# Differential attention between two routed feed-forward stages: the coefficient moves into a third transposed score pass, and the causal masks of the transposed passes move to GpSimd

## What was changed

- E2 times C is no longer a product on GpSimd. C's natural logarithm is taken on ScalarE, cut into three bf16 parts on GpSimd, turned, stored and loaded as three more rows of the stacked operand; a third transposed pass on TensorE gives score + log C, which ScalarE exponentiates into a buffer of its own (`E2C`). VectorE takes the greater of E1 and `E2C`.
- In the transposed passes TensorE adds no mask. GpSimd zeroes the diagonal blocks of E1, E2 and `E2C` with selects (8 + 6 a quad); TensorE's sums and VectorE's greater wait for them.
- The split of the maxima into bf16 parts moves from VectorE to GpSimd.
- E1 keeps three buffers, E2 has two, `E2C` four of 1024 elements. The stack has five slots instead of three, loaded ten steps ahead; the constant rows of all slots are written in the setup.

```diff
-E_SLOTS = 3
-STACKS = 3
-
-UNITS = [(0, 0, 2), (0, 2, 4), (1, 0, 2), (1, 2, 4), (2, 0, 4), (3, 0, 4)]
+E1_SLOTS, E2_SLOTS, T_SLOTS = 3, 2, 4
+STACKS = 5
+
+UNITS = [(0, [0]), (0, [1]), (1, [0]), (1, [1]), (2, [0, 1]), (3, [0, 1])]
 
 SUMS_AFTER = {1: [(0, 0)], 3: [(0, 1)], 5: [(1, 0)], 7: [(1, 1)], 8: [(2, 0)], 9: [(2, 1)], 10: [(3, 0), (3, 1)]}
 
 
 TURN_MAX, SCORES_T, SUM_LAG = 12, 15, 2
 SUMS_DONE = SCORES_T + SLOTS - 1 + SUM_LAG
-COPY_SUMS, BACK, COEF, TURN_COEF = SUMS_DONE + 1, SUMS_DONE + 2, SUMS_DONE + 3, SUMS_DONE + 4
...
+COPY_SUMS, BACK, COEF, LOG, TURN_LOG = [SUMS_DONE + k for k in (1, 2, 3, 4, 6)]
+T_AT = [36, 37, 39, 40, 42, 43]
+U_AT = [t + 1 for t in T_AT]
 USUM_AT = [41, 42, 44, 45]
+LOAD_AHEAD = 10
...
-                    for m in range(2):
-                        row = 64 * par + ROWS + 3 * m
-                        src = onesb if t == 1 + m else zerob
+                    for m in range(3):
+                        row = 64 * par + ROWS + PARTS * m
+                        src = onesb if (m > 0) == (t == 2) else zerob
                         for sl in range(STACKS):
-                            sp.dma_start(stack[row:row + 3, sl, t, :, :].rearrange("r h (k n) -> r (h k) n", n=P),
-                                         src[0:3, :].rearrange("r (a n) -> r a n", a=1).to_broadcast([3, 2 * BPB, P])).then_inc(aux_in, 16)
+                            sp.dma_start(stack[row:row + PARTS, sl, t, :, :].rearrange("r h (k n) -> r (h k) n", n=P),
+                                         src[0:PARTS, :].rearrange("r (a n) -> r a n", a=1).to_broadcast([PARTS, 2 * BPB, P])).then_inc(aux_in, 16)
...
-                        mask_pe(pe, ot[par][:, 0:len(items_t) * Wt].rearrange("p (m c) -> p m c", c=Wt)[:, :, 0:P],
-                                maskTb, len(items_t))
...
-                                            stack[r, slt, 0, h, j * P:SEQ], start=False, stop=True, skip_group_check=True)
+                                            stack[r, slt, 0, h, j * P:SEQ], start=True, stop=True)
...
+            def scaled_pe(pe, n, k):
+
+                j, hs = UNITS[k]
+                W = J_WIDTH[j]
+                o = [None, None]
+                for par in range(2):
+                    o[par] = empty(pe, "t", n, k, par)
+                if k == 0:
+                    pe.wait_ge(l_in[n % 2], 2 * 16 * (n // 2 + 1))
+                for m, h in enumerate(hs):
+                    for par in range(2):
+                        r = slice(64 * par, 64 * par + ROWS + 3 * PARTS)
+                        ins = pe.matmul(o[par][:, m * W:(m + 1) * W], stack[r, n % STACKS, 2, h, j * P:(j + 1) * P],
+                                        stack[r, n % STACKS, 0, h, j * P:SEQ], start=True, stop=True)
+                        if m == len(hs) - 1:
+                            ins.then_inc(job_p, 1)
...
-                taken(pe, "exp", n, s, 1)
+                pe.wait_ge(cut_p, 2 * BPB * n + GROUPS_BY[s])
...
-                    pe.wait_ge(c_d, n + 1)
-                    pe.transpose(empty(pe, "coef", n)[0:4 * BPB, 0:P], C[:, n % 3].rearrange("p a i -> p (a i)"), ident[:]).then_inc(job_p, 1)
+                    pe.wait_ge(lp_p, n + 1)
+                    pe.matmul(empty(pe, "log", n)[0:48, 0:P], LP[:, n % 2, :], identb[:], start=True, stop=True).then_inc(job_p, 1)
...
+                if s == 2 and n >= E2_SLOTS:
+                    a_.wait_ge(sums_p, n - E2_SLOTS + 1)
...
+            def scaled_act(a, n, k):
+                j, hs = UNITS[k]
+                cols = len(hs) * J_WIDTH[j]
+                u = n * len(UNITS) + k
+                if u >= T_SLOTS:
+                    a.wait_ge(u_d, u - T_SLOTS + 1)
+                for par in range(2):
+                    o = filled(a, "t", n, k, par)
+                    a.activation(E2C[:, u % T_SLOTS, par * cols:(par + 1) * cols], o[:, 0:cols], ACT.Exp).then_inc(job_a, 1)
...
+                    a.activation(LC[:, n % 2, :], C[:, n % 3].rearrange("p a i -> p (a i)"), ACT.Ln).then_inc(log_a, 1)
...
-            def split_dve(v, n):
...
             def greater_dve(v, n, k):
-                v.wait_ge(t_p, n * len(UNITS) + k + 1)
-                v.tensor_tensor(unit(n, 0, k), unit(n, 0, k), unit(n, 1, k), ALU.max).then_inc(u_d, 1)
+                j, hs = UNITS[k]
+                W, u = J_WIDTH[j], n * len(UNITS) + k
+                v.wait_ge(cutc_p, u + 1)
+                e1 = exps(0, n)[:, J_AT[j]:J_AT[j] + 4 * W].rearrange("p (b c) -> p b c", b=2)[:, :, hs[0] * W:(hs[-1] + 1) * W]
+                e2c = E2C[:, u % T_SLOTS, 0:2 * len(hs) * W].rearrange("p (b c) -> p b c", b=2)
+                v.tensor_tensor(e1, e1, e2c, ALU.max).then_inc(u_d, 1)
...
-            def scaled_pool(pool, n, k):
-                j, lo, hi = UNITS[k]
-                if k == 0:
-                    pool.wait_ge(c_in, 16 * (n + 1))
-                pool.tensor_tensor(unit(n, 1, k), unit(n, 1, k), cb[:, lo:hi, j * P:SEQ], ALU.mult).then_inc(t_p, 1)
+            def cut_pool(pool, e):
+
+                return pool.affine_select(out=e, in_=e, compare_op=ALU.is_ge, fill=0.0, base=0,
+                                          pattern=[[0, 4], [1, P]], channel_multiplier=-1)
+
+            def cut_sums_pool(pool, n, s):
+                taken(pool, "exp", n, s, 1)
+                for j, st in SUMS_AFTER[s]:
+                    W = J_WIDTH[j]
+                    e = exps(st, n)[:, J_AT[j]:J_AT[j] + 4 * W].rearrange("p (a c) -> p a c", c=W)[:, :, 0:P]
+                    cut_pool(pool, e).then_inc(cut_p, 1)
+
+            def cut_scaled_pool(pool, n, k):
+                j, hs = UNITS[k]
+                u, m = n * len(UNITS) + k, 2 * len(hs)
+                taken(pool, "t", n, k, 1)
+                e = E2C[:, u % T_SLOTS, 0:m * J_WIDTH[j]].rearrange("p (a c) -> p a c", a=m)[:, :, 0:P]
+                pool.affine_select(out=e, in_=e, compare_op=ALU.is_ge, fill=0.0, base=0, pattern=[[0, m], [1, P]],
+                                   channel_multiplier=-1).then_inc(cutc_p, 1)
...
+            def split_pool(pool, n):
...
+            def log_pool(pool, n):
+
+                lp = LP[:, n % 2].rearrange("p (x k y) -> p x k y", x=2, k=PARTS)
+                lc = LC[:, n % 2].rearrange("p (x y) -> p x y", x=2)
+                rl = RL[:].rearrange("p (x y) -> p x y", x=2)
+                pool.wait_ge(log_a, n + 1)
+                if n >= 1:
+                    pool.wait_ge(lp_p, n)
+                if n >= 2:
+                    done(pool, "log", n - 2)
+                pool.tensor_copy(lp[:, :, 0, :], lc).then_inc(lsplit_p, 1)
+                pool.wait_ge(lsplit_p, 3 * n + 1)
+                pool.tensor_tensor(rl, lc, lp[:, :, 0, :], ALU.subtract).then_inc(lsplit_p, 1)
+                pool.wait_ge(lsplit_p, 3 * n + 2)
+                pool.tensor_copy(lp[:, :, 1, :], rl).then_inc(lsplit_p, 1)
+                pool.wait_ge(lsplit_p, 3 * n + 3)
+                pool.tensor_tensor(lp[:, :, 2, :], rl, lp[:, :, 1, :], ALU.subtract).then_inc(lp_p, 1)
...
+                if cut_at(g):
+                    cut_sums_pool(pool, *cut_at(g))
+                if scaled_at(g):
+                    cut_scaled_pool(pool, *scaled_at(g))
+                n = quad_at(g, SLOTS)
+                if n is not None:
+                    split_pool(pool, n)
+                n = quad_at(g, LOG + 1)
+                if n is not None:
+                    log_pool(pool, n)
...
-            def coef_sp(sp, n):
-                taken(sp, "coef", n)
-                sp.dma_start(CD[n % 2].rearrange("(r q) -> r q", q=P), cT[:, n % 2, :]).then_inc(cd_out, 16)
-                sp.wait_ge(cd_out, 16 * (n + 1))
-                if n >= 1:
-                    sp.wait_ge(t_p, len(UNITS) * n)
-                sp.dma_start(cb[:].rearrange("p a q -> p (a q)"), CD[n % 2:n % 2 + 1, :].to_broadcast([P, 4 * SEQ])).then_inc(c_in, 16)
+            def log_sp(sp, n):
+                taken(sp, "log", n)
+                sp.dma_start(LD[n % 2].rearrange("b r (x q) -> (b r x) q", q=P), lT[:, n % 2, :]).then_inc(ld_out, 16)
+                sp.wait_ge(ld_out, 16 * (n + 1))
+                for par in range(2):
+                    row = 64 * par + ROWS + 2 * PARTS
+                    sp.dma_start(stack[row:row + PARTS, n % STACKS, 0, :, :].rearrange("r h n -> r (h n)"),
+                                 LD[n % 2, par]).then_inc(l_in[n % 2], 16)
...
-                sp.wait_ge(aux_in, 16 * 8 * STACKS)
-                for n in range(STACKS):
+                sp.wait_ge(aux_in, 16 * 12 * STACKS)
+                for n in range(QPB):
...
+                a.preload_act_table_set("natural_log_exp_and_others")
```

More of the change, by code:

```diff
@@ L35 @@
 MASKED = -3.0e38
+LAMBDA_MIN = 1e-30
 REGION = BATCH * SEQ + P
@@ L49 @@
 ROWS = TERMS * HD
-AUX = 6
+PARTS = 3
 QPB = HEADS // 4
@@ L176, in build @@
         C = sb("C", [P, 3, 4, BPB])
-        cT = sb("cT", [4 * BPB, 2, P])
+        LC = sb("LC", [P, 2, 16])
+        RL = sb("RL", [P, 16])
```

(63 more changed lines are left out.)

88 lines of the change are left out of this document (40 added, 48 removed).

## The program it belongs to

```python
x = x + 0.5 * ffn(layernorm(x))          # x is (4, 512, 128); 8 experts, each token takes the best one
x = x + attn(layernorm(x))
x = x + 0.5 * ffn(layernorm(x))

# attn, 16 heads of 8:
s1, s2 = q @ k1.T * 8**-0.5, q @ k2.T * 8**-0.5      # both causally masked
attn = softmax(s1) - sigmoid(lambda_logit) * softmax(s2)
attn = attn / maximum(sum(abs(attn), -1), 1e-6)
out = (attn @ v) @ Wo.T

# ffn: y = gelu(x @ w1[e] + b1[e]) @ w2[e] + b2[e], with e = argmax(x @ wr + br)
```

## The kernel as it stood

| what | value |
| --- | --- |
| median of 3 runs | 774.37 us (772.55 to 780.53) |
| the profiled execution's time, and its span | 774.68 us, 772.6 us |
| busy over the span: PE, DVE, ACT, POOL | 68%, 64%, 38%, 50% |
| chain that ended last, largest shares | DVE arena L1143 10%, DVE NM L1099 7%, POOL arena L1253 6%, PE sums L892 5%, DMA cb<-coefficients 3% |
| VectorE's L1143 beside no GpSimd work (around 442 to 449 us): 1024, 768, 512 elements | 1.22, 0.94, 0.68 us |
| GpSimd's select on 128x128 in the setup | 0.28 us |
| VectorE's split of the maxima (4 small operations, around 419 us) | 0.17 to 0.19 us each |
| sync queue: first padding copy of the first feed-forward stage, and its 4 issues | at 39.20 us, 4.54 us |
| sync queue: first tile load of the first feed-forward stage | at 48.52 us |
| chain: the first stack load of attention | at 143.28 us |

### Its profile

How to read it: one execution, slowest core, us unless ns; L and a number is a source line. 1 busy time by engine, 2 the same in 40 slices (tenths; PEclk the granted TensorE clock), 3 DMA queues, 4 the chain that set the end, 5 groups by cost and what they waited for, 6 DMA issues and landing times.

```text
span 772.6 us, 13172 instructions
## 1 busy us (share of the span) xinstructions
PE 524.1 (68%) x4410; PEld 270.6 (35%) x4410; DVE 497.8 (64%) x880; ACT 293.9 (38%) x675; POOL 386.8 (50%) x328
## 2 busy tenths in 40 slices
PE   3439953279985878886969689769689661326882
PEld 2328842023332323332423234223234220115782
DVE  3622221364798779998989898998887783541222
ACT  1014423035643464543555345444356320003451
POOL 5723433021076186686474855672765686531441
PEclk9999995567988799989889799899899775556996
DMA  8645542312212043212133121021111006014554
GB/s 228 102 112 167 165 124 89 128 48 82 90 33 89 1 171 99 87 35 88 57 107 106 47 89 60 30 88 62 43 59 59 39 17 204 0 23 129 165 171 137
DMA packets 51800, 70.09 MB, mean 91 GB/s; under 512 B 8152, under 2 KB 35192, under 8 KB 49688
## 3 DMA queue, kind: packets, MB, share of 16 engines
q1 hardware_dynamic: 48984, 63.61, 26.6%
q0 software_dynamic: 2496, 5.13, 2.0%
q10 hardware_dynamic: 256, 0.53, 0.5%
HBM read 51.51 MB, written 18.65 MB: 91 GB/s over the span
## 4 chain that ended last, share of the span: by engine, by line
PE 34%; DVE 26%; POOL 13%; DMA 10%; issue 8%; SPq 4%; ACT 4%; POOLq 0%; ACTq 0%; DVEq 0%
DVE arena L1143 10%; DVE NM L1099 7%; POOL arena L1253 6%; PE sums L892 5%; PE score L587 5%; PE score L867 3%; POOL rows_by_expert L489 3%; DMA cb<-coefficients 3%; PE sums L598 3%; PE sums L905 2%; PE score L839 2%; PE turn L598 2%; PE turn L877 2%; PE turn L839 2%; DVE xn_a L379 2%
## 5 line engine op out<-in xcount | busy, mean ns | idle before, releaser
L1253 POOL TENSOR_TENSOR arena<-arena,cb 128x1024 f32<-128x1024 f32 (+1 forms) x96 | 212.2, 2239 | 80.1 <-DMA cb<-coefficients 80.0
L1099 DVE TENSOR_REDUCE NM<-score 128x2 f32<-128x1024 f32 (+3 forms) x176 | 195.9, 1119 | 78.2 <-PE score L867 77.5
L999 ACT ACTIVATE arena<-turn 128x512 f32<-128x512 f32 (+1 forms) x320 | 160.3, 554 | 125.7 <-PE turn L877 125.5
L1143 DVE TENSOR_TENSOR arena<-arena 128x1024 f32<-128x1024 f32 (+1 forms) x96 | 164.3, 1716 | 25.0 <-POOL arena L1253 24.9
L892 PE MATMUL sums<-arena,VE 128*32 128x128 f32 (+3 forms) x1024 | 106.6, 505 | 2.0 <-ACT oT L1034 1.9
L839 PE MATMUL score<-maskb,identb 128*128 128x128 bf16 (+2 forms) x352 | 64.2, 268 | 41.1 <-DVE NM L1099 41.1
L650 POOL DMA_INDIRECT rows_by_token<-arena,home x46 | 44.0, 957 | 87.5 <-DVE arena L637 87.5
L867 PE MATMUL score<-stack 48*128 48x128 bf16 (+3 forms) x512 | 71.8, 330 | 20.0 <-DMA stack<-stacks 20.0
L839 PE MATMUL turn<-maskTb,identb 128*128 128x128 bf16 (+2 forms) x352 | 69.8, 261 | 15.9 <-ACT arena L999 14.9
L877 PE MATMUL turn<-stack 54*128 54x128 bf16 (+3 forms) x512 | 70.8, 324 | 7.3 <-DMA stack<-maxima 7.3
L905 PE MATMUL sums<-arena,ones 128*32 128x128 f32 (+3 forms) x512 | 54.0, 501 | 30.2 <-DVE arena L1143 30.2
(11 more groups left out here) (169 smaller groups left out, 641.4 us busy)
## 6 DMA issues: line engine op xcount, KB each, us to landing
cb<-coefficients SPq DMA_DIRECT2D x16, 1024.0 KB, 4.7
arena<-in_L_ffn_w_dram SPq DMA_DIRECT2D x46, 256.0 KB, 2.9
stack<-stacks SPq DMA_DIRECT2D x96, 96.0 KB
stacks<-parts SPq DMA_DIRECT2D x12, 384.0 KB, 2.5
stacks<-parts SPq DMA_DIRECT2D x12, 256.0 KB, 2.7
arena<-rows_by_expert SPq DMA_DIRECT2D x46, 64.5 KB, 1.9
arena<-rows_by_token SPq DMA_DIRECT2D x8, 256.0 KB, 3.5
stacks<-parts SPq DMA_DIRECT2D x12, 128.0 KB, 2.5
```

The source lines that it names most:

```text
L999: ins = a_.activation(EX[:, n % E_SLOTS, st, lo:lo + len(items) * W], o[:, 0:len(items) * W], ACT.Exp)
L1099: v.tensor_reduce(NM[:, n % 2].rearrange("p (b g i) -> p b g i", b=2, i=BPB)[:, :, at:at + m, w - 1], score[:, g % 2, :, 0:m * W].rearrang ...
L1143: v.tensor_tensor(unit(n, 0, k), unit(n, 0, k), unit(n, 1, k), ALU.max).then_inc(u_d, 1)
L1253: pool.tensor_tensor(unit(n, 1, k), unit(n, 1, k), cb[:, lo:hi, j * P:SEQ], ALU.mult).then_inc(t_p, 1)
```

## Timing with the edit

Slower: a run takes 4.3% more time than it did.

The changed kernel takes 808.07 us (median of 4 runs, 804.94 to 812.97) against 773.65 us for the kernel before (4 runs, 772.55 to 780.53): ratio 1.0431, 95% interval [1.0346, 1.0516]. It is slower by 4.3%.

A forecast was written before the change was run, and what follows sets the result against it. Attention was taken as bound by four engines near 20 us a quad, overlapping incompletely through three PSUM banks. 774 us plus 24 for the later start minus 55 in attention gave 743 us, with 716 to 770 for 8 in 10.

The forecast's parts named there:

- later start: Setup on the sync queue: 36 more issues of the stack's constant rows start the first feed-forward stage about 24 us late.
- minus 55 in attention: Attention: a quad takes 25.5 us, 3.4 us less, or 55 us less over 16 quads.
- VectorE: VectorE in attention: the greater's 164 us become about 100, the split leaves; about 25 us a quad falls to about 20.
- ScalarE and GpSimd: Attention, per quad: ScalarE from 13 to 20 us with 12 more exponentials; GpSimd trades 13 us for 14 selects, about 17.
- TensorE, "about 2 us less a quad, some 20 left": TensorE in attention: loses 69.8 us of masks, gains half of 70.8 us for the third pass.
- Four engines near 20 us, in order and tied by three PSUM banks, will not overlap fully: I expect 25.5 us a quad: Attention: incomplete overlap of four engines near 20 us leaves 25.5 us a quad, 3.4 us less than before.
- The strongest way to the other side: Attention: PSUM rotation and sums waiting for ScalarE, then GpSimd, save only 0.5 us a quad: 790 us; no separate chance given.

## Review

### Why the prediction was wrong

The prediction was 743 us, as 774, plus 24 for a later start, minus 55 in attention. Measured were 808.07 us against 773.65, ratio 1.0431 [1.0346, 1.0516].

The main cause of the measured outcome is the third transposed score pass. It puts 12 more score results a quad through the three PSUM banks that 22 others already use, between a TensorE that works in order and a ScalarE that must empty them. With the pass and its exponentials and selects left out, and all else of the change kept, the kernel took 704.66 us: the pass costs 103 us, and attention without it is 93 us shorter than before the change. The second cause is the later start, 25 us by itself.

**The later start: right.** 36 more issues of the stack's constant rows were forecast to delay the first feed-forward stage by 24 us. Its first tile load moved from 48.52 to 74.03 us, and at the start of attention 22.6 of these 25.5 us were left. With 12 wider issues in place of the 60 the load stood at 48.94 us and the kernel took 780.31 us, 27.8 us less.

**VectorE: right.** Its greater of two operands was forecast to fall from 164 to about 100 us once GpSimd's product was gone; it fell to 107.8 us. In attention VectorE went from 87.8 us busy of 100 to 69.2. The Trainium skill (GPSIMD Engine Reference, Key points) says that GpSimd shares its SBUF interfaces with VectorE, with contention for VectorE instructions that have two SBUF inputs. By that, this trace agrees: the greater, which has two, went from 1716 to 1123 ns in the mean when GpSimd's product gave way to shorter selects, while the maxima, which read PSUM alone, took 1119 ns before and 1125 after.

**ScalarE and GpSimd: right in size.** An exponential of the third pass took 529 ns, where about 0.5 us were forecast, and a select of four blocks 726 ns against 0.8 us. Neither engine was full: 64 and 54 us of 100. What the prediction put at nothing is GpSimd's place in the order. It makes the three parts of the logarithm right behind a select of the third pass, which waits for ScalarE, and TensorE wants them one step later: it idled 20.5 us for them in 15 of the 16 quads, and 2.4 us with the third pass left out. No run moved these operations, so what this wait costs by itself is open.

**TensorE, "about 2 us less a quad, some 20 left": the first step that failed.** The prediction took 69.8 us of mask products away and put half of 70.8 us for the third pass in their place, 34 us less in all. Measured in attention, at a granted clock of 0.85 both times, TensorE's busy time rose from 347.9 to 359.5 us: 22.5 us in each of the 16 quads, not 20. The forecast had subtracted the busy time of one row of the profile, but TensorE's products overlap: before the change the rows of its products in attention came to 442 us together, and the engine was busy for 347.9 us. Time that a row shares with its neighbours stays when the row goes. With the masks given back to TensorE and 128 of the selects taken from GpSimd, its busy time in attention rose by 22.6 us, with a faster clock (0.90 against 0.85), by which up to 45 us can be the masks' (an estimate), and the kernel took 810.54 us against 808.07. Without the third pass, whose own row has 38.7 us, TensorE's busy time in attention fell by 57.9 us, there too with a faster clock (0.92 against 0.85), so that perhaps 33 us of it are the products' (an estimate). The Trainium skill (Perfetto Trace Analysis, Identifying the Most-Contended Engine) calls the busy share of matmuls no good measure of how near TensorE is to its limit, since they are pipelined. How near it is no run here shows; what these runs show is that the busy time of one of its rows does not tell what the engine gains by dropping it.

**"Four engines near 20 us, in order and tied by three PSUM banks, will not overlap fully: I expect 25.5 us a quad": the second step that failed.** It allowed 5.5 us a quad above TensorE's work, less than the 7.5 us that TensorE had idled before, since VectorE would no longer hold it up. That half came true: TensorE's waits for VectorE in attention fell from 91.0 to 6.3 us. But those for ScalarE's exponentials rose from 12.7 to 76.0 us and that for GpSimd's parts of the logarithm came on top, so that TensorE idled 7.3 us a quad. A step with a unit of the third pass needs four banks within two to three microseconds, and there are three, each held until ScalarE has read it, which takes 0.4 to 0.6 us. The trace shows TensorE idle 0.82 us ahead of a third pass and 0.80 us ahead of the next row scores. The clearest sign that these waits count is the kernel in which TensorE asks for its two free banks behind the row scores and not ahead of them: with no work changed it took 795.36 us. With the third pass's exponentials cut from 529 to 200 ns it took 771.63 us, 17.5 us of that by less idle time of TensorE and 13.6 us by less busy time at a faster clock (0.88). With the third pass moved ahead of the sums, TensorE's work and clock were the same, its waits for the exponentials rose to 93.2 us and attention was 8.9 us longer (816.76 us; the interval meets that of the changed kernel). The result is 29.7 us a quad, 22.5 busy and 7.3 idle, where 25.5, 20 and 5.5 had been forecast: the work was missed by 2.5 us and the idle time by 1.8 us.

**The strongest way to the other side: right in kind, too small.** It was that hand-overs pace attention so that a quad saves only 0.5 us, for 790 us. They did, and a quad lost 0.5 us. What it also blamed, sums waiting for GpSimd's selects, is not so: TensorE idled 1.8 us for them over the span.

How much of the 103 us would remain with a fourth bank is open: the program's eight banks are all in use, and no run tried it. Open too is why the granted clock rose in the kernels without the third pass, with its short exponentials or with the masks (0.92, 0.88 and 0.90 in attention, 0.85 in the kernel before and in the changed one), so the shares of work, clock and waiting in the 103 us are not separated.

### What to carry to other kernels

Before moving work to the engine that is less busy, count the results that go through each shared buffer in a step, and price a full cycle of it: one writer in order, a few banks and one reader make the reader's latency the writer's. Do not price pipelined products by the busy time of their own row; here TensorE was to have 34 us less work in attention and had 11.6 us more, masks of 69.8 us by their row could be given back without a longer time, and scores of 38.7 us cost 103. Look also at what an in-order engine does just before a result that another one waits for. And look at where setup issues stand in their queue: 36 small DMAs that no one needed for another 100 us cost 25 us, because the first stage's loads stood behind them.

### What the runs showed of the hardware that was not expected

- Mask products added to PSUM ahead of the scores cost much less than their row of the profile says, where TensorE is waiting anyway: 352 of them, 69.8 us by their row before, add 22.6 us of busy time in attention (up to 45 us at an equal clock, an estimate) and take away 20.1 us of idle time. The kernel with them, and with 128 selects fewer, differs by 2.5 us, inside its interval.
- The time that the sync queue takes for an issue grows neither with the bytes nor with the number of contiguous runs: 24 runs of 256 bytes on 3 partitions took 0.74 us (11.14 us for 15 issues), 15 runs of 2048 bytes on 3 partitions 1.25 us (14.94 us for 12), and the load of a 128x128 weight, 128 rows of 512 bytes, 0.43 us. What sets it these runs do not show; 12 of the wider issues wrote what 60 of the narrow ones did, in 15 us instead of 46.
- With selects in the place of the product VectorE's two-input greater is still above its time beside an idle GpSimd: its 1024-element form took 1828 ns in the mean over the span before, 1363 ns after, and 1220 ns where GpSimd was idle. How much of the rest is the selects' is not shown: with 128 of the 224 left out it took 1331 ns, with the other 96 left out 1319 ns.
